# Sums of the additive attention split between VectorE and GpSimd

### What is the reference?

```python
def _L1_attn_ref(x, Wt, Wx, bh, Wa, ba):
    ATT_WIDTH = 32
    q = jnp.einsum('btf,fu->btu', x, Wt)[:, :, None, :]
    k = jnp.einsum('bsf,fu->bsu', x, Wx)[:, None, :, :]
    h = jnp.tanh(q + k + bh)
    e = jnp.einsum('btsu,uo->bts', h, Wa) + ba[0]
    ...
    band = (lower[:, None] <= idx[None, :]) & (idx[None, :] < lower[:, None] + ATT_WIDTH)
    e = e - 10000.0 * (1.0 - band.astype(e.dtype))
    a = jax.nn.softmax(e, axis=-1)
    v = jnp.einsum('bts,bsf->btf', a, x)
    return v
```

### What was edited?

The sums of positions 3, 7, 11, ... 27 (every fourth, without the last) are made by GpSimd, the other 25 by VectorE. ScalarE waits for the counter of the engine that made the sum. The wait of each sum for its tile in the ring stays as it was, on either engine.

```diff
-        def add(dve, i):
+        third = [i for i in range(WIN) if i % 4 == 3 and i < WIN - 1]
+        sum_third = sb["attn_cleared"]
+
+        def add(engine, own, i):
             if i >= R:
-                dve.wait_ge(e_done, (i - R) // 4 + 1)
+                engine.wait_ge(e_done, (i - R) // 4 + 1)
             s0, t0 = starts(order[i])
             nc_out = hs[i % R][:, :].rearrange("p (g i) -> p g i", i=WIN)
             qv = qp[:, QL + t0:QL + t0 + SPAN].rearrange("p (g i) -> p g i", i=WIN)
             k0 = HALF + s0
             kv = kp[:, k0:k0 + SPAN - WIN + 1:WIN].rearrange("p (g a) -> p g a", a=1).to_broadcast([128, SPAN // WIN, WIN])
-            nc.vector.tensor_tensor(nc_out, qv, kv, ALU.add).then_inc(sum_ready, 1)
+            return own.tensor_tensor(nc_out, qv, kv, ALU.add)
...
+            @block.gpsimd
+            def _(pool):
+                pool.wait_ge(qk_ready, 2)
+                for i in third:
+                    add(pool, nc.gpsimd, i).then_inc(sum_third, 1)
+
...
                 for i in range(WIN):
-                    act.wait_ge(sum_ready, i + 1)
+                    if i in third:
+                        act.wait_ge(sum_third, 6 + third.index(i) + 1)
+                    else:
+                        act.wait_ge(sum_ready, len([p for p in range(i + 1) if p not in third]))
...
                 for i in range(WIN):
-                    add(dve, i)
+                    if i not in third:
+                        add(dve, nc.vector, i).then_inc(sum_ready, 1)
```

### What does the profiler show before the change?

One profiled execution on the slowest core, in us unless ns is written; L12 is line 12 of the kernel. 1 busy time (PEld: TensorE's weight loads), 2 busy tenths in 40 slices (PEclk: granted clock), 3 DMA queues, 4 the chain that ended last, 5 costly groups with the idle time before them and its releaser, 6 DMA issues. The chain is left out here.

```text
span 1007.9 us, 24170 instructions
## 1 busy us (share of the span) xinstructions
PE 755.3 (75%) x7837; PEld 475.8 (47%) x7837; DVE 726.9 (72%) x1812; ACT 640.9 (64%) x1445; POOL 586.4 (58%) x760
## 2 busy tenths in 40 slices
PE   2776888888888888888888859956376521999960
PEld 2453444445444544454445424421165420899950
DVE  2585788888888888888888861759766772677757
ACT  2566778888888888888888823229524320988850
POOL 0045686776777867767778649810005775466660
PEclk9895999999999999999999979978855555999985
DMA  9009999990000000000000024023001111233317
GB/s 226 1 2 181 164 203 153 10 5 0 0 0 0 0 0 0 0 0 0 0 0 0 0 54 116 0 75 112 0 3 35 51 48 58 70 89 94 89 56 250
DMA packets 109053, 54.07 MB, mean 54 GB/s; under 512 B 42689, under 2 KB 100825, under 8 KB 109009
## 3 DMA queue, kind: packets, MB, share of 16 engines
q1 hardware_dynamic: 102624, 43.34, 28.1%
q0 software_dynamic: 4544, 9.38, 2.8%
q10 hardware_dynamic: 1840, 0.79, 0.4%
HBM read 21.49 MB, written 29.44 MB: 51 GB/s over the span
## 5 line engine op out<-in xcount | busy, mean ns | idle before, releaser
L534 DVE SCALAR_TENSOR_TENSOR l_m<-l_m,l_eta,lp_g 128x256 f32<-128x256 f32 x512 | 219.3, 475 | 38.8 <-PE lp_g L646 26.0
L383 POOL TENSOR_TENSOR s_w<-l_kw,l_m 128x512 f32<-128x512 f32 x192 | 238.4, 1279 | 12.1 <-DVE l_m L534 12.0
L480 ACT ACTIVATE l_kw<-s_w,l_keep_lr 128x256 f32<-128x256 f32 x384 | 171.3, 507 | 0.0
L1332 POOL DMA_INDIRECT f_yg<-f_yr,f_xmeta x78 | 78.4, 1005 | 54.3 <-DVE f_yr L1649 41.5
L1327 POOL DMA_INDIRECT f_xg<-f_xrow,f_place x64 | 63.3, 989 | 54.7 <-DVE f_place L1558 36.1
L473 ACT COPY l_wt<-lp_b 128x512 f32<-128x512 f32 x96 | 56.4, 588 | 28.5 <-PE lp_b L639 28.5
L1307 ACT ACTIVATE f_hh<-fp_v,f_bcol 128x256 f32<-128x256 f32 x156 | 61.2, 476 | 13.1 <-PE fp_v L1427 8.6
L388 POOL TENSOR_TENSOR l_kw<-s_w,l_keep 128x512 f32<-128x512 f32 x64 | 65.2, 1040 | 0.0
L639 PE MATMUL lp_b<-s_cst,s_w 128*128 128x128 f32 x384 | 62.2, 285 | 2.2 <-ACT s_w L521 1.3
L639 PEld LDWEIGHTS lp_b<-s_cst,s_w 128*128 128x128 f32 x384 | 43.4, 142 | 32.6 <-ACT l_wt L473 13.7
L1427 PE MATMUL fp_v<-f_xf,s_w_hi 128*128 128x256 bf16 x312 | 54.4, 276 | 2.7 <-DVE f_xmeta L1629 2.3
(11 more groups left out here) (317 smaller groups left out, 2016.9 us busy)
## 6 DMA issues: line engine op xcount, KB each, us to landing
f_xg<-s_pad SPq DMA_DIRECT2D x1, 17280.0 KB, 106.1
f_xt<-f_xg SPq DMA_DIRECT2D x39, 130.0 KB
r_w<-in_L_ffn_W_dram SPq DMA_DIRECT2D x16, 256.0 KB, 3.2
s_w<-f_yg SPq DMA_DIRECT2D x16, 256.0 KB, 3.7
xs<-in_x_dram SPq DMA_DIRECT2D x8, 256.0 KB, 7.8
t_w<-in_L_ffn_W_dram SPq DMA_DIRECT2D x8, 256.0 KB
out_dram<-s_x SPq DMA_DIRECT2D x8, 256.0 KB, 3.0
s_xsh<-s_xl SPq DMA_DIRECT2D x4, 448.0 KB, 3.5
```

The source lines that it names most:

```text
L383: nc.gpsimd.tensor_tensor(W[k][:, half(h), :], KW[k][:, half(h), :], M[k][:, half(h), :], ALU.add).then_inc(w_ready[k], 1)
L480: m = nc.scalar.mul(KW[k][:, b, :], W[k][:, b, :], keep_lr[:, b:b + 1])
L534: i = nc.vector.scalar_tensor_tensor(out=M[k][:, b, :], in0=M[k][:, b, :], scalar=eta[:, b:b + 1], in1=ps_g[b][:, 0:256], op0=ALU.mult, op ...
L1332: nc.gpsimd.indirect_dma_start(sb["yg"][:, :], bass.IndirectOffsetOnAxis(ap=xmeta[:, j, a, 0:1].bitcast(mybir.dt.int32), axis=0), yr[j % R ...
```

### How long did it take before?

| | |
|---|---|
| time, median of 3 runs | 1007.53 us (1006.69 to 1008.3) |
| profiled execution | 1009.67 us, span 1007.9 us |
| TensorE, matmul | 755.3 us (75%) |
| VectorE | 726.9 us (72%) |
| ScalarE | 640.9 us (64%) |
| GpSimd | 586.4 us (58%) |
| VectorE's 32 sums, line 1032 | 37.5 us, 1252 ns each |
| ScalarE's 32 tanh, line 1059 | 1057 ns each (median) |
| the stage of the sums | 677.8 to about 718 us |
| start of the experts' stage after it | 729.4 us |

### Faster or slower?

Run time went up by 0.88%.

The kernel with the split sums is slower by 0.9%: 1.0088 of the time before, 95% interval 1.006 to 1.0116. On the 1007.53 us of before that is 1016.4 us, 8.9 us more (6.0 to 11.7). The median of its own runs is 1017.38 us, that of before beside them 1008.3 us.

What follows compares the result with a forecast made beforehand. The prediction took VectorE's sums to bound the stage. Turns with GpSimd add 5.8 to 7.6 us and a lower TensorE clock up to 1.4 us, giving 1014.3 us, 6.8 us above 1007.53, range 1011.3 to 1017.3.

Steps and rivals of the forecast that it cites:

- The two engines take turns: Sum stage: with both inputs of each sum in SBUF on both engines, VectorE stands still during nearly all of GpSimd's time.
- VectorE's sums bound the stage and a delay goes through to the end: Sum stage: VectorE's 32 sums, 37.53 us in a row, set its length; last matmuls, copies and softmax follow the last sum.
- one pair of products near 71 us: Trace before: VectorE's 2048-element product, started 0.03 us after GpSimd's 3.64 us one, took 5.75 us against 2.28 alone.
- The adds take 43.3 to 45.1 us: Sum stage: VectorE's 25 sums, 29.3 us, plus seven GpSimd turns, 14.0 to 15.8 us, instead of 37.5: 5.8 to 7.6 more.
- GpSimd's turn: Each of the seven moved sums, 1056 elements: 2.0 to 2.26 us, sized from GpSimd's products and a subtraction.
- The 2.26: Upper time of a GpSimd sum: its subtraction of 1024 elements, 2.19 us, scaled to 1056 elements.
- Nothing else is lost in the stage than the clock of the last group: Sum stage: beyond the turns only TensorE's last group may lengthen, up to 1.4 us; nothing is gained back elsewhere.
- Up to 1.4 us for a lower granted clock in the last group: TensorE's last group, 1.92 us before, may run at a lower clock like the first group, 3.33 us: up to 1.4 more.
- That splitting costs as such: Rival set for the copy of k in PSUM: stage stays between 45 and 51.5 us, kernel 1013 to 1018; no chance given.
- A fixed price of each hand-over: Rival set for the ring of 12: 1.5 us a GpSimd sum, stage stays 51.5 us, kernel 1017; no chance given.

### Why the kernel got slower, and where the prediction held

**The cause.** From the first sum to the copy of the energies the stage took 40.66 us before and 51.51 us after the change: 4.7 us more because VectorE and GpSimd take turns, 5.6 us because VectorE waits for tiles, 0.55 us behind the last sum. The two engines take turns on these sums, since VectorE reads both inputs from SBUF while GpSimd reads its own from there too. The seven sums that left VectorE took 7 x 1.17 = 8.2 us of its time; as turns of GpSimd they took 12.9 us (42.2 - 25 x 1.173, or 1.84 us each). This made the row of sums 42.2 us long instead of 37.5. With VectorE's k operand taken from a copy in PSUM, the split and the ring unchanged, no sum waited for the other engine (longest 1.255 us against 3.085), the stage fell from 51.5 to 37.9 us and the kernel to 0.9974 (0.9958 to 0.999) of the time before, in spite of an added copy of 1.04 us. This agrees with the Trainium skill, page "SBUF — State Buffer", section "Who interferes with whom": a VectorE instruction with two SBUF inputs contends with a GpSimd instruction that reads SBUF, and one with at most one SBUF input, outside the two-port performance modes, does not.

**The second half of the loss.** The other 5.6 us are VectorE waiting for a free tile in the ring. GpSimd's sum of position 7 was free to start at once, and took a turn between VectorE's sums 1 and 2. So the first group of four, on which TensorE waits, began 9.43 us after the first sum instead of 5.99. All eight tiles were filled after 10.75 us, and VectorE stood for 2.09 us until that group was done. The same happened in the next two rounds of eight (2.30 and 1.23 us). With 12 tiles VectorE's waits vanished (stage 45.4 us). With 8 tiles and GpSimd held back until VectorE had finished the group before, the first group began 7.61 us after the first sum and the waits fell to 1.2 us (stage 46.6 us). These kernels took 1.0037 (1.0024 to 1.0049) and 1.0035 (1.0017 to 1.0053) of the time before, against 1.0088 (1.006 to 1.0116) with the waits.

**The steps of the prediction.** It forecast 1014.3 us, between 1011.3 and 1017.3, slower with a chance of 0.89.

- *VectorE's sums bound the stage and a delay goes through to the end*: held. The stage grew by 10.85 us, and the work behind it took the same 289.5 us.
- *The two engines take turns*, read from one pair of products near 71 us where VectorE's needed 5.75 us: held, and it carried the sign.
- *The adds take 43.3 to 45.1 us*: 42.2 us. GpSimd's turn was mis-sized, at 2.0 to 2.26 us where 1.84 us was measured. The 2.26 came from a subtraction without a repeated operand. With nothing in its way, in the run with k in PSUM, GpSimd's sum lasted 2.02 us and two in a row filled 4.00 us. A turn costs less than that, so a part of each GpSimd sum passes beside a sum of VectorE's; which part, no run shows.
- *Nothing else is lost in the stage than the clock of the last group*: here the prediction failed. It added up the turns as if the ring never stopped them and left out the 5.6 us of waits for tiles. The trace before shows no such wait, but it shows how close one was (the two rows below): VectorE's ninth sum, the first that needs a used tile, ended at 688.44 us and so began at 687.19 us, 0.08 us after the first group's end (683.78 + 3.33). The seventeenth began 0.16 us after the third group's end. Which sum a second engine may start early had to be read from the code, where each of GpSimd's waits counts only TensorE's groups.
- *Up to 1.4 us for a lower granted clock in the last group*: 2.38 us against 1.92, so 0.46 us.

Rows of the kernel before, VectorE's eighth and ninth sum and TensorE's third group:

```profile
685.97 2.47 DVE L1032 TENSOR_TENSOR t_h<-s_qp,s_kp 128x1056 f32<-128x1056 f32 x2
...
693.09 3.29 PE L1087 MATMUL tp_v<-t_h,s_wag 128*32 128x512 f32 x16 [2.79 <-ACT t_h L1059]
```

The missing 5.6 us and the over-sized turns (5.8 to 7.6 us where 4.7 was measured) went opposite ways. The terms of the forecast add up to 5.8 to 9.0 us, and the stage of the profiled execution grew by 10.85 us, more than all of them. The kernel's time grew by 8.9 us (6.0 to 11.7), and the forecast of +6.8 us lies 2.1 us under it. That 1016.4 us falls inside the range is therefore in part luck: the direction and the turns were right, the size was not explained by them alone. The median of the kernel's own runs, 1017.38 us, is 0.08 us above the range.

**TensorE's clock in the waits.** In the kernel with the split sums TensorE sat idle for 10.1 and 7.0 us ahead of two groups, which then took 3.35 and 3.64 us, where a group takes 1.93 us at its fastest. Busy time of each engine in the stretches of these two groups (the number behind POOL's is the granted clock):

```profile
684.50:688.00 3.50, 3.35 (x16) 0.68 (x16) 1.41 (x3) 3.50 (x4) 0.00 (x0) 0.57 0.99 340
697.20:700.90 3.70, 3.69 (x17) 0.93 (x18) 1.43 (x2) 3.70 (x4) 0.00 (x0) 0.50 0.00 0
```

A granted share of 0.50 is the lower of the two levels, 1.2 GHz. VectorE waits for the end of just these groups, and the third time for one of 2.60 us. But slow groups alone don't make the waits. Before the change the first and the third group took 3.33 and 3.29 us too, at a granted clock of 0.57 and 0.56, and VectorE waited for neither. With 12 tiles two groups took 3.64 and 3.35 us without a wait. With GpSimd held back three groups took 3.52, 3.64 and 3.37 us, and VectorE waited 0.43, 0.52 and 0.25 us for them. So the order of the sums and the length of the ring decide how much of a slow group is felt. An estimate is that in the kernel with the split sums 1.4 + 1.7 + 0.7 us of the waits would go if these groups took 1.93 us. This overlaps with the 4.4 us that the order gave back, since the two are more than 5.6 us together. No run tried that order with the clock held, so this share stays open.

**Which rival is out.** That splitting costs as such, through semaphores or GpSimd's slowness in the ring, is ruled out by the run with k in PSUM. A fixed price of each hand-over (1.5 us a GpSimd sum would explain the whole loss) is ruled out by the run with a ring of 12 tiles: the stage fell by 6.1 us and its turns cost 1.80 us each, less than the 2.02 us that a GpSimd sum lasts alone.

One rival no run separates: that the engines take turns because both read the same q and k tiles. The run with k in PSUM gave VectorE a k of its own as well as one SBUF input less, and no run gave it a second copy of k in SBUF. Against this rival stands a pair in the kernel before, near 71 us: there the two engines multiplied different halves of a tensor, and VectorE's product took 5.75 us, 2.14 us beyond GpSimd's end.

### What carries over to other kernels?

Before moving part of VectorE's elementwise work to GpSimd, look in the trace for a pair of the same kind that runs at the same time, and compare VectorE's duration there with its duration alone. If VectorE's piece has two SBUF inputs and GpSimd's reads SBUF too, as here, each moved piece costs GpSimd's time instead of VectorE's; an operand of VectorE in PSUM can set it free. When two engines feed one ring in order, look also at which of them may start a later piece early, as it can take the turn or the tile that the next group needs. Read from the trace how long after its release each tile is used again: where that is only 0.08 us, as here, longer sums can turn into waits.

### What was not expected?

- The low cost of a turn. Over seven sums GpSimd's share in turns was 1.84 us, and 1.80 us with the ring of 12, less than the 1.97 to 2.04 us that its sum lasts when nothing hinders it; no extra time for handing over can be seen.
- GpSimd got every second turn: its sum, issued 0.05 us after VectorE's first, lasted 3.04 us (about 1.2 us of waiting), and VectorE's next one 3.09 us. No sum in this stage lasted long enough to have been kept out for two sums of the other engine (the longest are 3.09 us on VectorE and 3.10 us on GpSimd).
- VectorE's sum lasts the same 1.25 us with one operand in PSUM as with both in SBUF.
